# A second set of staging slots and PSUM banks for the first two batches of a routed graph layer

### What is the reference?

```python
scores = x.mean(axis=1) @ router_w + router_b          # x: 16 x 512 x 512
top1 = jnp.argmax(scores, axis=-1)
W = expert_w[top1]                                     # 4 experts of 512 x 512
support = jnp.einsum('bnh,bhk->bnk', x, W)
out = jnp.einsum('bnm,bmk->bnk', adj, support)
# mean and var of out for each expert, over all batches that chose it
y = (out - m) * inv * bn_gamma[top1][:, None, :] + bn_beta[top1][:, None, :]
return _layernorm(x + jax.nn.relu(y), axis=-1)
```

### What does the change do?

Batch 1 gets two staging slots of its own, out of the output area of later batches. Its four x chunks are issued right behind those of batch 0, ahead of the router rows; its four adj chunks follow the router rows. The adj chunks of batch 0 are issued from ScalarE's queue. `route(0)` waits for the router rows and bias alone; gamma and beta have a semaphore that is waited for at the batch norm. T of batch 0 goes to `o_bank`, T of batch 1 to `t_bank`. The second aggregation runs chunk by chunk over three banks (the score of batch 0 uses the fourth bank first), then the fourth bank. GpSimd makes two lo chunks of adj instead of three, VectorE two instead of one. `load_xa(2)` no longer waits for GpSimd's lo chunks.

```diff
+        x_stage1, a_stage1 = OUT0 + B - 4, OUT0 + B - 3
...
+        loaded_router, loaded_bn = sem("loaded_router"), sem("loaded_bn")
+        loaded_xc = [[sem(f"loaded_x{i}_chunk{c}") for c in range(C)] for i in range(2)]
+        loaded_ac = [[sem(f"loaded_a{i}_chunk{c}") for c in range(C)] for i in range(2)]
...
+        POOL_LO = 2
...
-            def load_chunks(i):
-
-                for c in range(C):
-                    if i:
-                        sp.wait_ge(xlo_done, C * (i - 1) + c + 1)
-                        sp.wait_ge(xsum_done, i)
-                    sp.dma_start(slot(x_stage, c), x_by4[i, :, c * H:(c + 1) * H]).then_inc(loaded_xc[c], 16)
-                    if i:
-                        sp.wait_ge(alo_done, C * (i - 1) + c + 1)
-                    sp.dma_start(slot(a_stage, c), adj_by4[i, :, c * N:(c + 1) * N]).then_inc(loaded_ac[c], 16)
+            def load_x_chunk(i, c):
+                sp.dma_start(slot(x_stage1 if i else x_stage, c), x_by4[i, :, c * H:(c + 1) * H]).then_inc(loaded_xc[i][c], 16)
...
-            load_chunks(0)
-            sp.dma_start(rw[:, :, :].rearrange("p e h -> p (e h)"), router_wt.partition_broadcast(P)).then_inc(loaded_const, 16)
-            sp.dma_start(rb[:, :], router_b.partition_broadcast(P)).then_inc(loaded_const, 16)
-            sp.dma_start(gb[:, 0], gamma).then_inc(loaded_const, 16)
-            sp.dma_start(gb[:, 1], beta).then_inc(loaded_const, 16)
-            load_chunks(1)
+            for c in range(C):
+                load_x_chunk(0, c)
+            for c in range(C):
+                load_x_chunk(1, c)
+            sp.dma_start(rw[:, :, :].rearrange("p e h -> p (e h)"), router_wt.partition_broadcast(P)).then_inc(loaded_router, 16)
+            sp.dma_start(rb[:, :], router_b.partition_broadcast(P)).then_inc(loaded_router, 16)
+            for c in range(C):
+                sp.dma_start(slot(a_stage1, c), adj_by4[1, :, c * N:(c + 1) * N]).then_inc(loaded_ac[1][c], 16)
+            sp.dma_start(gb[:, 0], gamma).then_inc(loaded_bn, 16)
+            sp.dma_start(gb[:, 1], beta).then_inc(loaded_bn, 16)

             sp.wait_ge(loaded_w, 16)
-            sp.wait_ge(alo1_done, C - 1)
             with sp.Fori(2, B) as i:
                 load_xa(i)
...
-            for c in range(C - 1):
+            for c in range(POOL_LO):
                 pool.wait_ge(ahi_done, C + c + 1)
-                nc.gpsimd.tensor_tensor(alo[:, c, :], slot(a_stage, c), ahi[:, c, :].bitcast(F32),
+                nc.gpsimd.tensor_tensor(alo[:, c, :], slot(a_stage1, c), ahi[:, c, :].bitcast(F32),
                                         ALU.subtract).then_inc(alo1_done, 1)
             load_w(0, first=True)
-            sum_x(1, chunks=True)
+            sum_x(1, x_stage1, chunks=True)
...
-                nc.scalar.activation(thi[:, c, :], t_bank[c][:, :], ACT.Copy).then_inc(thi_done, 1)
+                nc.scalar.activation(thi[:, c, :], (o_bank if first else t_bank)[c][:, :], ACT.Copy).then_inc(thi_done, 1)
...
+            for c in range(C):
+                act.dma_start(slot(a_stage, c), adj_by4[0, :, c * N:(c + 1) * N]).then_inc(loaded_ac[0][c], 16)
             act.wait_ge(const_set, 2)
             nc.scalar.activation(high[:, :], eps[:, :], ACT.Sqrt).then_inc(table_loaded, 1)
             for c in range(C):
-                chunk_hi(0, c, xhi0, ahi0)
-            for c in range(C):
-                if c == C // 2:
-                    t_hi(0, 0, first=True)
-                chunk_hi(1, c, xhi, ahi)
-            t_hi(0, 1, first=True)
-            t_hi(0, 2, first=True)
-            t_hi(0, 3, first=True)
+                x_chunk_hi(0, c, xhi0, x_stage)
+                a_chunk_hi(0, c, ahi0, a_stage)
+            for c in range(C):
+                x_chunk_hi(1, c, xhi, x_stage1)
+            for c in range(C):
+                a_chunk_hi(1, c, ahi, a_stage1)
+            for c in range(C):
+                t_hi(0, c, first=True)
...
+                lo(part, stage, hi, c).then_inc(xlo_done, 1)
...
+                lo(part, stage, hi, c).then_inc(alo_done, counts)
...
+            def t_lo(i, c, first=False):
                 dve.wait_ge(thi_done, C * i + c + 1)
-                nc.vector.tensor_tensor(tlo[:, c, :], t_bank[c][:, :], thi[:, c, :].bitcast(F32),
+                nc.vector.tensor_tensor(tlo[:, c, :], (o_bank if first else t_bank)[c][:, :], thi[:, c, :].bitcast(F32),
...
                 if first:
-                    dve.wait_ge(loaded_const, 64)
+                    dve.wait_ge(loaded_router, 32)
...
             for c in range(C):
-                chunk_lo(0, c, (xhi0, xlo0), (ahi0, alo0))
+                x_chunk_lo(0, c, xlo0, xhi0, x_stage)
+                a_chunk_lo(0, c, alo0, ahi0, a_stage)
+            x_chunk_lo(1, 0, xlo, xhi, x_stage1)
+            x_chunk_lo(1, 1, xlo, xhi, x_stage1)
             route(0, first=True)
-            for c in range(C):
-                if c == C // 2:
-                    t_lo(0, 0)
-                    pick(0, first=True, bank=o_bank[0])
-                chunk_lo(1, c, (xhi, xlo), (ahi, alo))
-            t_lo(0, 1)
-            t_lo(0, 2)
-            t_lo(0, 3)
+            x_chunk_lo(1, 2, xlo, xhi, x_stage1)
+            x_chunk_lo(1, 3, xlo, xhi, x_stage1)
+            pick(0, first=True)
+            for c in range(POOL_LO, C):
+
+                a_chunk_lo(1, c, alo, ahi, a_stage1, counts=1 + POOL_LO if c == C - 1 else 1)
+            for c in range(C):
+                t_lo(0, c, first=True)
             route(1)
             w_lo(0, range(1))
             pick(1, bank=o_bank[1])
...
+            dve.wait_ge(loaded_bn, 32)
...
-                        if m == C - 1 and h == C // 2:
-                            score(0, o_bank[0])
                         cols = slice(h * P, (h + 1) * P)
-                        mm = product(t_bank[h][:, :], ((xhi0[:, m, cols], xlo0[:, m, cols]), (ahi0[:, m, :], alo0[:, m, :])),
+                        mm = product(o_bank[h][:, :], ((xhi0[:, m, cols], xlo0[:, m, cols]), (ahi0[:, m, :], alo0[:, m, :])),
                                      m == 0, m == C - 1)
                         if m == C - 1:
                             mm.then_inc(t_full, 1)
...
-                for h in range(C):
-                    pe.wait_ge(tlo_done, h + 1)
-                    for m in range(C):
-                        if h == C - 1 and m == C // 2:
-                            score(1, o_bank[1])
-                        if h == 0 and m < C - 1:
-                            pe.wait_ge(xlo_done, C + m + 1)
-                            pe.wait_ge(alo1_done, m + 1)
-                        elif h == 0:
-                            pe.wait_ge(alo_done, C + 1)
-                        cols = slice(h * P, (h + 1) * P)
-                        mm = product(t_bank[h][:, :], ((xhi[:, m, cols], xlo[:, m, cols]), (ahi[:, m, :], alo[:, m, :])),
-                                     m == 0, m == C - 1)
-                    mm.then_inc(t_full, 1)
+                def part(m, h):
+                    cols = slice(h * P, (h + 1) * P)
+                    mm = product(t_bank[h][:, :], ((xhi[:, m, cols], xlo[:, m, cols]), (ahi[:, m, :], alo[:, m, :])),
+                                 m == 0, m == C - 1)
+                    if m == C - 1:
+                        mm.then_inc(t_full, 1)
+
+                for m in range(C):
+                    pe.wait_ge(xlo_done, C + m + 1)
+                    if m < POOL_LO:
+                        pe.wait_ge(alo1_done, m + 1)
+                    else:
+                        pe.wait_ge(alo_done, 2 * C if m == C - 1 else C + m + 1 - POOL_LO)
+                    for h in range(C - 1):
+                        if m == 0 and h == 1:
+                            score(0, scores_ps)
+                        part(m, h)
+                pe.wait_ge(scores_read, 1)
+                for m in range(C):
+                    if m == C // 2:
+
+                        pe.wait_ge(tlo_done, C)
+                        score(1, o_bank[1])
+                    part(m, C - 1)

...
                 if first:
                     pe.wait_ge(scores_read, 2)
+                    pe.wait_ge(tlo_done, C)
```

More of the change, by code:

```diff
@@ L123, in build @@
         scores_ps = t_bank[C - 1]
-        loaded_const = sem("loaded_const")
-        loaded_xc = [sem(f"loaded_x_chunk{c}") for c in range(C)]
-        loaded_ac = [sem(f"loaded_a_chunk{c}") for c in range(C)]
+        loaded_router, loaded_bn = sem("loaded_router"), sem("loaded_bn")
+        loaded_xc = [[sem(f"loaded_x{i}_chunk{c}") for c in range(C)] for i in range(2)]
+        loaded_ac = [[sem(f"loaded_a{i}_chunk{c}") for c in range(C)] for i in range(2)]
         alo1_done = sem("alo1_done")
@@ L273, in load_w, with sum_x @@
                                w_v[bass.ds(e, 1)].rearrange("e p c k -> (e p) c k")).then_inc(loaded_w_last if last else loaded_w, 16)
-            def sum_x(i, chunks=False):
+            def sum_x(i, stage=x_stage, chunks=False):
```

(35 more changed lines are left out.)

### What does the profiler show before the change?

The page is one execution under the profiler, slowest core; times in us unless marked ns, Lnnn a source line. Parts: engine busy times, 40 slices in busy tenths (PEclk is TensorE's granted clock), DMA queues, the critical chain, the costliest instruction groups (busy, mean ns, idle before and its releaser), DMA issues.

```text
span 458.6 us, 7186 instructions
## 1 busy us (share of the span) xinstructions
PE 410.3 (89%) x1890; PEld 342.2 (75%) x1890; DVE 370.2 (81%) x856; ACT 255.4 (56%) x509; POOL 96.0 (21%) x110
## 2 busy tenths in 40 slices
PE   7799899999999999999999999999999984465471
PEld 6588688888888888888888888888888884464461
DVE  4868968787877878787878787877773889999996
ACT  4525454545454545454454636263643359999995
POOL 3443404040404030312213030404000021111111
PEclk9989999999999999999999999999999998867856
DMA  7735634435252425252626161525022976999968
GB/s 221 238 101 189 262 111 164 144 131 178 96 183 91 183 91 183 91 189 86 202 78 229 54 254 56 225 79 196 0 91 103 354 263 215 379 388 406 365 238 311
DMA packets 28315, 85.07 MB, mean 186 GB/s; under 512 B 2064, under 2 KB 2064, under 8 KB 24592
## 3 DMA queue, kind: packets, MB, share of 16 engines
q1 hardware_dynamic: 23952, 68.18, 41.0%
q0 software_dynamic: 4352, 16.78, 10.5%
HBM read 68.18 MB, written 16.78 MB: 185 GB/s over the span
## 4 chain that ended last, share of the span: by engine, by line
PE 71%; DVE 10%; ACT 7%; issue 4%; DMA 4%; SPq 1%; ACTq 1%; POOLq 0%; DVEq 0%; POOL 0%
PE bank L751 23%; PE bank L753 23%; PE bank L752 23%; ACT router_w_rows L450 3%; DVE arena L703 3%; PE bank L858 2%; DMA gamma_beta<-beta_dram 2%; ACT arena L434 2%; DMA arena<-w_dram 2%; DVE xlo L499 2%; DVE arena L646 1%; DVE junk L545 1%; DMA arena<-x_dram 1%; ACT junk L450 1%; DVE arena L716 1%
## 5 line engine op out<-in xcount | busy, mean ns | idle before, releaser
L751 PE MATMUL bank<-ahi,xhi 128*128 128x512 f32 x256 | 102.5, 400 | 4.0 <-DVE tlo L531 2.1
L753 PE MATMUL bank<-ahi,xlo 128*128 128x512 f32 x256 | 100.3, 392 | 0.0
L752 PE MATMUL bank<-alo,xhi 128*128 128x512 f32 x256 | 100.2, 392 | 0.0
L751 PE MATMUL bank<-thi,whi 128*128 128x512 f32 x240 | 93.4, 389 | 0.0
L753 PE MATMUL bank<-thi,wlo 128*128 128x512 f32 x240 | 93.4, 389 | 0.0
L752 PE MATMUL bank<-tlo,whi 128*128 128x512 f32 x240 | 93.4, 389 | 0.0
L379 ACT ACTIVATE thi<-bank 128x512 fp32r<-128x512 f32 x64 | 38.0, 597 | 74.2 <-PE bank L753 73.6
L369 ACT ACTIVATE whi<-arena 128x512 fp32r<-128x512 f32 x60 | 32.9, 620 | 71.6 <-DMA arena<-w_dram 71.6
L858 PE MATMUL bank<-ident,arena 128*128 128x128 f32 x256 | 44.7, 349 | 31.2 <-ACT arena L434 25.2
L531 DVE TENSOR_TENSOR tlo<-bank,thi 128x512 fp32r<-128x512 f32 x64 | 43.8, 688 | 32.4 <-ACT thi L379 32.4
L499 DVE TENSOR_TENSOR xlo<-arena,xhi 128x512 fp32r<-128x512 f32 x64 | 46.3, 780 | 26.1 <-ACT xhi L347 21.8
(11 more groups left out here) (89 smaller groups left out, 543.4 us busy)
## 6 DMA issues: line engine op xcount, KB each, us to landing
arena<-x_dram SPq DMA_DIRECT2D x30, 1024.0 KB, 5.2
arena<-w_dram POOLq DMA_DIRECT2D x16, 1024.0 KB, 5.8
arena<-adj_t_dram SPq DMA_DIRECT2D x14, 1024.0 KB, 4.8
out_dram<-arena SPq DMA_DIRECT2D x13, 1024.0 KB, 7.1
out_dram<-arena SPq DMA_DIRECT2D x12, 256.0 KB, 2.5
arena<-x_dram SPq DMA_DIRECT2D x8, 256.0 KB, 5.2
arena<-adj_t_dram SPq DMA_DIRECT2D x8, 256.0 KB, 5.3
router_w_rows<-router_wt_dram SPq DMA_DIRECT2D x1, 1024.0 KB, 7.4
```

The costliest lines, as they stand in the source:

```text
L751: nc.tensor.matmul(dst, shi, mhi, start=start, stop=False)
L752: nc.tensor.matmul(dst, shi, mlo, start=False, stop=False)
L753: return nc.tensor.matmul(dst, slo, mhi, start=False, stop=stop)
```

### How long did it take before?

| what | value |
|---|---|
| time, median of 3 runs (range) | 460.14 us (460.13 to 460.38) |
| span of the profiled execution (its own time is not given apart) | 458.6 us |
| busy: PE, DVE, ACT, POOL | 410.3, 370.2, 255.4, 96.0 us |
| chain that ended last, by engine | PE 71%, DVE 10%, ACT 7%, issue 4%, DMA 4% |
| router rows, 1024 KB, issue to landing | 7.4 us |
| one chunk of x, 256 KB, issue to landing, median of 8 | 5.2 us |
| one router reduction on VectorE (L545) | 690 ns, 4 for each batch |
| one 128x512 matmul in a steady row | 389 to 400 ns of record, one every 0.23 us |

### What did the forecast say?

It took the chain to the first expert choice, set by the router rows' landing, as the bound: rows 17 us, reductions to 20, then xlo chunks and pick, choice 22.4 to 24.5 against 23.85; gain 0.8, so 459.3 us, range 457.2 to 461.5.

### Faster or slower?

New time over old: 1.0024, so close to no change.

Over 20 executions of each kernel the changed one took 461.14 us (460.22 to 464.14) and the one before 460.35 us (459.35 to 461.51). The ratio is 1.0024, with a 95% interval of 1.0014 to 1.0033: about 1.1 us slower (the two medians alone differ by 0.8 us). The profiled execution of the changed kernel took 462.01 us, with a span of 460.4 us, 1.8 us above the span of before; it is one execution and lies 0.9 us above the median of its kernel, so the trace shows where the time goes, and the medians how much it is.

The account below looks back on a forecast made before the run.

Parts of the forecast that it names:

- Its frame: In the first 50 us, the end should move about as much as the time of the first choice of an expert.
- Beta no longer holds back the reductions: On VectorE, the router reductions no longer wait for beta, which landed at 16.03 us in the kernel before.
- The router rows land near 17 us, about 4.2 MB at 300 GB/s: In the DMA queues, 2.7 of about 4.2 MB move by 12 us; the rest needs 5 us at some 300 GB/s.
- Four reductions (3 us) give 20 us: On VectorE, four router reductions taking 3 us follow the rows' landing near 17 us and end at 20 us.
- Two xlo chunks cost 1.4 us or 3.44: Before the pick, two lo chunks of x cost 1.4 us, or 3.44 us where GpSimd works beside them.
- The sum: Rows, reductions, xlo chunks and a 1 us pick put the choice at 22.4 to 24.5 us, against 23.85; likely gain 0.8.
- The slower way that was named: Router rows share bandwidth with adj chunks, land at 19 us; choice 25.5, kernel 461.8 us. Slower by over 0.2%: chance 0.23.
- Most of what TensorE saves turns into slack: TensorE could save up to 4 us in aggregations, but most becomes slack ahead of the expert's weight.
- 1.5 us to spare: On TensorE, new waits may lower the clock, but project(0) has 1.5 us to spare before the wait ending at 51.4 us.

### Why was the prediction wrong?

The prediction was 459.3 us, faster by 0.8. Measured were 461.14 us, about 1.1 us slower: inside the stated range of 457.2 to 461.5, but the other way. Its frame held for the changed kernel: the end moved about as much as the first choice of an expert. In the traces the choice moved from 23.70 to 25.91 us (+2.2), the point where TensorE leaves the start-up (the score of batch 2) from 51.39 to 53.15 (+1.8), and the 407.2 us behind that point did not change in any of eight kernels.

**The main cause** is that the four router reductions of batch 0 on VectorE began later, at 19.11 us instead of 16.05, and half of them ran beside GpSimd's new work, at 1.66 us instead of 0.69. In the kernel before they ended at 18.95 us, in the changed one at 23.95. The shorter way from there to the pick gave back 2.8 of these 5.0 us. The run that shows it moved only the reductions, from behind the first two lo chunks of batch 1 to in front of them, in a kernel that had the old issue order of transfers: 459.62 us instead of 461.31, with ratios to the kernel before of 0.9990 (0.9976 to 1.0004) and 1.0028 (1.0016 to 1.0040). In its trace the reductions began at 15.81 us instead of 18.27, all took 0.69 us, and the choice came 1.05 us earlier; the weight also landed 1.2 us faster, which that edit does not explain, so how much of the gain went through the choice is not shown. The same line moved in the changed kernel itself was not run; by its trace the bias, at 19.05 us, would still have held the reductions.

Point by point:

- "Beta no longer holds back the reductions": true and without worth. Beta landed at 16.03 us in the kernel before; in the changed one VectorE had other work until 19.11 us.
- "The router rows land near 17 us, about 4.2 MB at 300 GB/s": right for the rows, which were issued at 8.28 us and took 8.3 us, so 16.6 us, but by luck: only 2.4 MB had moved by 12 us instead of 2.7, and then 416 GB/s flowed instead of 300. And the reductions wait for the 2 KB bias too, which was issued behind the rows at 8.85 us and landed at 19.05; the forecast had no term for it.
- "Four reductions (3 us) give 20 us": **this is the step that failed**, in both factors. It took the landing of the rows, put at 17 us, for the start of the reductions, which was 19.11 us. Two limits ended there together, the bias and VectorE's order. That order has ten lo chunks in front of the reductions, for eight before, and the second of the four chunks of batch 0 came 4 us late (ScalarE took it up at 10.84 us, for 6.91 before): with 1 MB of adj on a second queue and 1 MB of x directly behind, the DMA engines moved 191 GB/s from 4 to 8 us, for 314 before, and VectorE was busy for 0.97 us of these four. And it priced a reduction at 0.69 us, though the trace of before already had two lo chunks at 3.44 us for 1.4 beside GpSimd, in the very stretch into which the reductions moved. The four took 4.8 us, for 2.9 before, and ended at 23.95 us instead of 20.
- "Two xlo chunks cost 1.4 us or 3.44": right at the low end, 1.28 us; the contention fell on the reductions instead.
- The sum: 17, 3, 1.4 or 3.44, and 1 us give a choice at 22.4 to 24.4 us, against 23.85. The middle of that is a gain of 0.4 us; the 0.8 us that was forecast leans to the fast end, with no number for the lean.
- The slower way that was named (the rows share bandwidth and land at 19 us, 461.8 us) was half right: the rows were in time, the bias was not. Its choice at 25.5 us and its 461.8 us came near the measured 25.91 and 461.14, from another cause. The bias became the only limit when the adj chunks were put back on SyncE alone: the second x chunk was then early again, but VectorE waited 2.7 us for the bias, until 19.41 us, and the kernel took 461.73 us (1.0027 of the kernel before on its chip). With rows and bias ahead of the x of batch 1 instead, the bias landed at 16.0 us, VectorE's order held the reductions until 18.45, and the kernel took 461.81 us (1.0043). Undoing one of two limits that end together gains nothing.
- "Most of what TensorE saves turns into slack" and "1.5 us to spare" before the score of batch 2: it saved nothing, and 0.18 us were left. TensorE idled 2.15 us before the first aggregation, ran most of its first chunk at 1.2 GHz, and idled 1.54 us before its second chunk, so that the second aggregation began at 22.8 us, for 22.98 before, and had no wait for the adj of batch 1. Then TensorE waited 2.59 us for the second score (0.59 of full clock in the next 4 us, partly at 1.2 GHz). That score hangs on the first choice as well, over GpSimd's sum of x of batch 1, which stands behind the load of the first weight. So there are two ways from the choice to the end, and the second was within 0.18 us of being the longer one.

The Trainium skill, "DMA: Bandwidth & Descriptors", section "Issuing engines are not separate DMA queues", says that transfers from several engines run on the same 16 DMA engines and interleave, and that only issue time is saved. The traces agree: with adj on the second queue the bytes came no sooner (191 GB/s from 4 to 8 us, for 314 in the kernel before and 301 with adj put back on SyncE alone), and the second x chunk came 4 us later. The Trainium skill, "GPSIMD Engine Reference", section "Key points", says that GpSimd contends with VectorE instructions that have two SBUF inputs. This case agrees: the reductions, which read two SBUF tiles, took 1.66 us beside GpSimd and 0.69 us alone, while the remainders of T, which read one operand from PSUM, were not slowed in the kernel before: three of them took 1.88 us from 25.57 us on, with GpSimd at work on its sum from 26.36.

What stays open: how the 4 us of the late chunk divide between the second queue and the x of batch 1 behind it. Each was undone alone: ScalarE took the chunk up at 7.05 us with the adj chunks back on SyncE (which also put the x of batch 1 behind them all), and at 9.14 us with the router rows and bias ahead of the x of batch 1, instead of 10.84. Why the first weight took 5.9 to 7.3 us to land is open too. And a kernel with the old issue order of transfers, the choice right behind the reductions and all lo chunks of adj of batch 1 on VectorE had the choice at 20.0 us and was level with the kernel before (0.9999, 0.9987 to 1.0011). Why it brought nothing is read from one trace: TensorE waited 4.06 us for its first lo chunk of batch 1, ran at half clock until about 30 us, and had no slack left; no run removed that.

### What carries over to other kernels?

When a transfer is issued earlier, look at what its consumer does in its own written order: work placed ahead of a critical short chain turns the arrival of data for later batches into the start of that chain. Price each instruction of the chain beside what the neighbour engine will be doing at its new time, not at its mean. And when two limits end together, undoing one gains nothing; the trace of that run names the other.

### What did the runs show of the hardware?

- Issuing more at once slowed the issue itself: eight x chunks took SyncE 7.3 us in the changed kernel (0.94 to 8.24), beside four adj chunks from ScalarE, up to 2.0 us for one `dma_start`, while the first seven alternating chunks of the kernel before took 0.4 to 0.9 us each.
- The 2 KB bias took longer to land than the 1 MB of rows issued just ahead of it, in each of the seven kernels that issued batch 1 at once: 9.2 to 10.4 us for 7.3 to 9.8. In the kernel before, where batch 1 was held back, it took 7.1 us for 7.4.
- In the kernel with the choice right behind the reductions, after an idle of 4.06 us, TensorE's matmuls of 128x512 came one every 0.43 us for 14 of them, then every 0.23 us. In the changed kernel the clock fell to its half after idles of 2.15 and 2.59 us, and was full again behind one of 1.54 us.
- GpSimd's subtractions slowed VectorE's reductions of 128x512 from 0.69 to 1.66 us; with those subtractions moved to VectorE all four took 0.69 us.
